# Routing in a two-layer mixture-of-experts kernel: slot order by one-hot matmuls and gathers, and the shared FFN in pieces

**Trace summary.** One profiled execution on the slowest core, in us unless ns is written; L12 is line 12 of the kernel. 1 busy time (PEld: TensorE's weight loads), 2 busy tenths in 40 slices (PEclk: granted clock), 3 DMA queues, 4 the chain that ended last, 5 costly groups with the idle time before them and its releaser, 6 DMA issues.

```text
span 479.1 us, 7580 instructions
## 1 busy us (share of the span) xinstructions
PE 400.1 (84%) x2440; PEld 319.0 (67%) x2441; DVE 211.8 (44%) x577; ACT 136.8 (29%) x344; POOL 120.6 (25%) x144
## 2 busy tenths in 40 slices
PE   8699999669807999999999998599995009999991
PEld 7588888555603667767767764468884009999991
DVE  2786888535503545445445441346654200122121
ACT  1112222212002243443343342254442003432420
POOL 0345556630660010000000000566510420112122
PEclk9999999757966999999999999869999557999997
DMA  8997750409222038010010000332992250786100
GB/s 263 362 400 267 280 228 1 155 23 369 85 77 87 22 73 190 27 39 22 22 44 22 22 22 13 110 103 87 330 409 100 60 155 1 280 313 239 40 8 21
DMA packets 20622, 64.31 MB, mean 134 GB/s; under 512 B 4105, under 2 KB 11324, under 8 KB 17524
## 3 DMA queue, kind: packets, MB, share of 16 engines
q1 hardware_dynamic: 13926, 50.76, 29.3%
q0 software_dynamic: 4768, 10.27, 7.9%
q10 hardware_dynamic: 1902, 2.94, 1.8%
HBM read 52.42 MB, written 11.99 MB: 134 GB/s over the span
## 4 chain that ended last, share of the span: by engine, by line
PE 73%; POOL 6%; DVE 6%; DMA 5%; issue 4%; ACT 2%; SPq 1%; POOLq 0%; DVEq 0%; ACTq 0%
PE psum L1267 14%; PE psum L1430 8%; PE psum L1441 7%; PE psum L1269 5%; PE psum L1280 5%; PE psum L1279 4%; PE psum L1134 4%; POOL rows_by_slot L552 3%; PE psum L1122 3%; PE psum L1176 3%; PE psum L1156 3%; PE psum L1382 3%; DMA x_sb<-in_x 3%; PE psum L1392 2%; PE psum L1199 2%
## 5 line engine op out<-in xcount | busy, mean ns | idle before, releaser
L1267 PE MATMUL psum<-wres,xgT 128*64 x192 | 88.0, 609 | 1.8 <-DVE xgT L979 1.4
L1269 PE MATMUL psum<-wt,xgT 128*64 128x512 f32 x192 | 87.6, 607 | 0.0
L566 POOL DMA_INDIRECT wres<-results_by_slot,slots x16 | 16.4, 1026 | 129.6 <-DMA results_by_slot<-y_sb 125.7
L1267 PEld LDWEIGHTS psum<-wres,xgT 128*64 128x64 f32 x192 | 25.5, 139 | 34.3 <-issue 33.1
L1279 PE MATMUL psum<-wres,hT 128*64 x192 | 44.1, 379 | 2.3 <-ACT hT L613 2.3
L1280 PE MATMUL psum<-wt,hT 128*64 128x256 f32 x192 | 44.1, 379 | 0.0
L785 DVE TENSOR_TENSOR h_sb<-h_sb,psum 128x256 f32<-128x256 f32 x48 | 20.2, 421 | 52.8 <-ACT h_sb L696 52.8
L1430 PE MATMUL psum<-wres 128*128 128x150 f32 x256 | 37.1, 306 | 0.7 <-DVE wres L1079 0.7
L1430 PEld LDWEIGHTS psum<-wres 128*128 128x128 f32 x256 | 36.0, 203 | 1.1 <-issue 0.9
L775 ACT ACTIVATE wres<-psum,b 128x150 f32<-128x150 f32 x64 | 24.6, 386 | 42.5 <-PE psum L1430 36.1
L984 DVE COPY wt<-wres 128x512 f32 x96 | 36.1, 420 | 0.7 <-issue 0.7
(11 more groups left out here) (180 smaller groups left out, 683.8 us busy)
## 6 DMA issues: line engine op xcount, KB each, us to landing
wres<-in_experts SPq DMA_DIRECT2D x8, 2304.0 KB, 9.1
wres<-in_w SPq DMA_DIRECT2D x16, 1024.0 KB, 8.0
wres<-in_ctx SPq DMA_DIRECT2D x10, 361.0 KB, 3.7
rows_by_slot<-consts POOLq DMA_DIRECT2D x1, 2409.4 KB, 16.4
wres<-rows_by_slot SPq DMA_DIRECT2D x8, 301.2 KB, 3.8
rows_by_slot<-consts POOLq DMA_DIRECT2D x1, 2048.0 KB, 8.7
xg<-rows_by_slot SPq DMA_DIRECT2D x16, 128.0 KB, 2.0
results_by_slot<-y_sb SPq DMA_DIRECT2D x16, 128.0 KB, 1.7
```

The costliest lines, as they stand in the source:

```text
L1267: mm(bank(j, rows=ROWS0), xgT[:, k * P:k * P + ROWS0], gu_part(off, k, j), start=k == 0, stop=k == KC - 1)
L1269: last = mm(bank(j)[ROWS0:P], xgT[:, k * P + ROWS0:(k + 1) * P], wt[j * KC + k][:, :], start=k == 0, stop=k == KC - 1)
```

**Old kernel.**

| what | value |
|---|---|
| median of three runs | 478.32 us (475.92 to 478.44) |
| the profiled execution's own time | 480.9 us |
| its span | 479.1 us |
| PE busy | 400.1 us, 84% of the span |
| VectorE, ScalarE, GpSimd busy | 211.8, 136.8, 120.6 us |
| mean granted TensorE clock | 0.904 of full speed |
| granted clock from 130 to 150 us, and from 370 to 392 us | 0.62 and 0.50 |
| PE busy from 130 to 150 us, and from 370 to 392 us | 5.81 of 20 us and 1.13 of 22 us |
| PE busy from 150 to 300 us | 146.31 of 150 us |
| all recorded waits of PE from 318 to 364 us | 2.0 us |
| ScalarE's load of an activation table at 115.52 us | 1.28 us |
| indirect scatters of stage A's rows: issue to landing, median | 2.7 us |
| indirect gathers of the expert results: issue to landing, median | 3.0 us |
| the 128-row load of a step: issue to landing, median | 2.0 us |
| the 150-row load of an expert: issue to landing, median | 3.8 us |

**Computes.**

```python
x = x + L0_xattn(_layernorm(x), ctx_1024)      # linear attention with softmaxed q and k
x = x + L0_ffn(_layernorm(x))
x = x + L1_xattn(_layernorm(x), ctx_1024)      # softmax attention
x = x + L1_ffn(_layernorm(x))

# L0_ffn: two experts for each token, and a shared FFN for all tokens
logits = normed @ router_w.T
probs = jax.nn.softmax(logits, axis=-1)
top_v, top_i = jax.lax.top_k(probs, 2)
gates = jax.nn.softmax(top_v, axis=-1)
comb = sum(one_hot(top_i, E) * gates[..., None], axis=1)
for e in range(E):
    out = out + comb[:, e, None] * _swiglu(normed, gate_up_w[e], down_w[e])   # width 768
out = out + _swiglu(normed, shared_gate_up_w, shared_down_w)                  # width 256

# L1_ffn: one expert for each token, at most C = 150 rows for each expert
pos = cumsum(onehot, axis=0)[chosen_e] - 1.0
kept = pos < C
buf = zeros((E, C, D)).at[chosen_e, pos_c].add(x_flat * kept)
h = gelu(buf @ w1 + b1)                                                       # width 1024
y = (h @ w2 + b2)[chosen_e, pos_c] * (chosen_p * kept)
```

**Patch.** The scatters by slot and both cleared buffers go. The rows are stored to DRAM in token order as soon as each batch has them (rows_of_layer0, rows_of_layer1). For each choice, VectorE makes one-hot rows of its place in the tile (64 wide) and of its tile (32 wide, times the token number); 32 small matmuls sum their products to the token number of each slot, and each step, or expert, gathers its rows by those numbers with an indirect DMA (16 of 128 rows in layer 0, 16 of 75 rows in layer 1). A slot with no token has a number out of bounds and is left as it is, zero or old.

The shared FFN's first half, before in two halves of 400 tokens after the logits, is cut into 8 pieces of 200 tokens by 128 columns. Six of them stand in the last beats of stage A, two after the logits. Its second half stands around the routing. The upper tiles' weights of the first step are copied before its rows are waited for. The first layer norm takes the batches in groups of 2, 2 and 4 where it took 2 and 6, with x loaded in three parts. In stage C the transposes of p, the scores and the transposes of xn4 change places in a beat.

```diff
+                after(sp, s.nrm_ready, n + 1)
+                sp.dma_start(xg_dram[n * TOK:(n + 1) * TOK, :], row(rows_sb, n)).then_inc(s.rows_stored, 16)
...
-            def load_rows0(i):
-                half = (s.xg_even, s.xg_odd)[i.half]
-                sp.dma_start(xg[i.half][:, :], xg_dram[ds(i.n * P, P), :]).then_inc(half, 16)
-
-            after(sp, s.scattered, 16 * TOPK * NB)
-            load_rows0(beat(0, 0))
-            load_rows0(beat(0, 1))
...
+                after(sp, s.xn4_made, n + 1)
+                sp.dma_start(xe_dram[n * TOK:(n + 1) * TOK, :], pay[:, n * PAY:(n + 1) * PAY]).then_inc(s.rows_stored, 16)
+            for e in range(NE - WB):
+                after(sp, s.down1_done, e + 1)
+                load_layer1(e + WB)
...
-            pool.wait_ge(s.zeroed0, 16)
-            pool.wait_ge(s.nrm_kept, NB)
-            for k in range(TOPK):
-                pool.wait_ge(s.slots_ready, k + 1)
-                for n in range(NB):
-                    nc.gpsimd.indirect_dma_start(
-                        out=xg_dram, out_offset=bass.IndirectOffsetOnAxis(ap=slots0[:, k * NB + n:k * NB + n + 1], axis=0),
-                        in_=rows_sb[:, n * C:(n + 1) * C], in_offset=None).then_inc(s.scattered, 16)
-            after(pool, s.down_done, 2)
-            clear(xe_dram, NE * CAP, NE * CAP // 10, s.zeroed1)
+            after(pool, s.nrmT_ready, NB)
+            for h in range(2):
+                nc.gpsimd.memset(xg[h][:, :], 0.0).then_inc(s.zero_pad, 1)
+            pool.wait_ge(s.zero_pad, 10)
+            pool.wait_ge(s.rows_stored, 16 * NB)
+            pool.wait_ge(s.index_ready, 1)
+            for n in range(STEPS):
+                after(pool, s.xg_transposed, n - 1)
+                nc.gpsimd.indirect_dma_start(
+                    out=xg[n % 2][:, :], out_offset=None, in_=xg_dram,
+                    in_offset=bass.IndirectOffsetOnAxis(ap=index0[:, n:n + 1], axis=0),
+                    bounds_check=NT - 1, oob_is_err=False).then_inc((s.xg_even, s.xg_odd)[n % 2], 16)
...
+            def gather_rows1(e):
+                after(pool, s.y1_ready, e - XB + 1)
+                for m in range(2):
+                    nc.gpsimd.indirect_dma_start(
+                        out=xe_part(e, m, 0, PAY), out_offset=None, in_=xe_dram,
+                        in_offset=bass.IndirectOffsetOnAxis(ap=tokens[:, 2 * e + m:2 * e + m + 1], axis=0),
+                        bounds_check=NT - 1, oob_is_err=False).then_inc(xe_in(e), 16)
...
+            def gate(i):
+
+                after(act, s.sh_up_done, i + 1)
+                after(act, s.sh_hid, i - 1)
+                nc.scalar.activation(sh_sg[i % 2], bank(i % 2, PW), ACT.Silu).then_inc(s.sh_silu, 1)
...
             act.wait_ge(s.centred, 1)
             nc.scalar.activation(be["exp"][:, :], be["cent"][:, :], ACT.Exp).then_inc(s.exponentials, 1)
+            for i in range(PIECES - 2, PIECES):
+                gate(i)
...
+            def shared_hidden(i):
+
+                p, g = i // KC, i % KC
+                after(dve, s.sh_silu, i + 1)
+                tt(sh_hT[:, g * NT + p * PW:g * NT + (p + 1) * PW], sh_sg[i % 2], bank(i % 2, PW, at=C), ALU.mult).then_inc(s.sh_hid, 1)
+
+            def shared_sum(n):
+
+                after(dve, s.sh_down_done, n + 1)
+                tt(row(x_sb, n), bank(SHARED_BANKS[n % 4], C, TOK), row(x_sb, n), ALU.add).then_inc(s.x1s_ready, 1)
...
+                    shared_hidden(0)
...
+                if t == NB + 1:
+                    shared_hidden(2)
+                if t == NB + 2:
+                    shared_hidden(3)
...
+                    after(dve, s.x2_in, 16)
+                    first_moments(2, 4)
+                if a == 1:
+                    first_norms(2, 4)
                     after(dve, s.x_in, 16)
-                    first_moments(2, NB)
-                if a == 1:
-                    first_norms(2, NB)
+                    first_moments(4, NB)
+                if a == 2:
+                    first_norms(4, NB)
...
+            for i in range(PIECES - 2, PIECES):
+                shared_hidden(i)
+            for n in range(2):
+                shared_sum(n)
...
-            nc.vector.tensor_copy(rank[:, :], bank(4, (NB + 1) * NE)).then_inc(s.rank_copied, 1)
-            dve.wait_ge(s.rank_copied, 1)
-            then(tt(split(over_edge[:, :], NE), each(rank[:, NB * NE:], TILES // 2), split(const("tile_edge"), NE), ALU.is_gt))
+            then(tt(split(pick12, TOPK), bank(4, NB * NE, TOK).unsqueeze(1).to_broadcast([TOK, TOPK, NB * NE]), split(hot12[:, :], TOPK), ALU.mult))
+            then(tt(split(over_edge[:, :], NE), each(bank(4, NE, P, at=NB * NE), TILES // 2), split(const("tile_edge"), NE), ALU.is_gt))
+            then(reduce(rank, by_choice(pick12), ALU.add))
             then(reduce(tiles_n[:, :], split(over_edge[:, :], NE), ALU.add))
+            then(tt(by_choice(beyond), each(rank, EDGES0), const("edges0", TOK).unsqueeze(1).to_broadcast([TOK, TOPK * NB, EDGES0]), ALU.is_ge))
             then(nc.vector.tensor_tensor_scan(tiles_scan[:, :], tiles_n[:, :], zero8[:, :], 0.0, ALU.add, ALU.add))
+            then(reduce(tile, by_choice(beyond), ALU.add))
             then(tt(first_tile[:, :], tiles_scan[:, :], tiles_n[:, :], ALU.subtract))
-            then(nc.vector.tensor_scalar(base_row[:, :], first_tile[:, :], float(ROWS0), None, ALU.mult))
-            then(tt(by_token("rows"), split(rank[0:TOK, 0:NB * NE], NB),
-                    base_row[0:TOK, :].unsqueeze(1).to_broadcast([TOK, NB, NE]), ALU.add))
-            for k, (hot, pick, slot) in enumerate((("hot1", "pick1", "slot1"), ("hot2", "pick2", "slot2"))):
-                then(tt(be[pick][:, :], be["rows"][:, :], be[hot][:, :], ALU.mult))
-                then(reduce(tb[slot][:, :], by_token(pick), ALU.add))
-                nc.vector.tensor_copy(slots0[:, k * NB:(k + 1) * NB], tb[slot][:, :]).then_inc(s.slots_ready, 1)
-
+            then(nc.vector.scalar_tensor_tensor(place, tile, -float(ROWS0), rank, ALU.mult, ALU.add))
+            then(tt(by_choice(pick12), by_choice(hot12[:, :]), first_tile[0:TOK, :].unsqueeze(1).to_broadcast([TOK, TOPK * NB, NE]), ALU.mult))
+            then(reduce(tilen, by_choice(pick12), ALU.add))
+            then(tt(tilen, tilen, tile, ALU.add))
+            then(tt(by_choice(tile_hot), each(tilen, TILES), const("halves_first", TOK).unsqueeze(1).to_broadcast([TOK, TOPK * NB, TILES]), ALU.is_equal))
+            tt(by_choice(places), each(place, ROWS0), const("count", TOK)[:, 0:ROWS0].unsqueeze(1).to_broadcast([TOK, TOPK * NB, ROWS0]),
+               ALU.is_equal).then_inc(s.onehots_ready, 1)
+            per_choice = tile_hot.rearrange("p (k n m) -> p k n m", k=TOPK, n=NB)
+            for k in range(TOPK):
+                tt(per_choice[:, k], per_choice[:, k], each(const("token", TOK), TILES), ALU.mult).then_inc(s.onehots_ready, 1)
...
+            after(dve, s.ids_done, 1)
+            nc.vector.tensor_scalar(index0[:, :], bank(7, STEPS), float(NT), None, ALU.add).then_inc(s.index_ready, 1)
+            for n in range(2, 6):
+                shared_sum(n)
...
+            then(tt(pick12[:, 0:NB * NE], be["hot1"][:, :], bank(4, NB * NE, TOK), ALU.mult))
+            then(reduce(pos, split(pick12[:, 0:NB * NE], NB), ALU.add))
+            then(tt(split(be["half"][:, 0:2 * NB], NB), each(pos, 2), const("edges1", TOK).unsqueeze(1).to_broadcast([TOK, NB, 2]), ALU.is_ge))
+            then(reduce(half, split(be["half"][:, 0:2 * NB], NB), ALU.add))
+            then(nc.vector.scalar_tensor_tensor(pos, half, -float(HALF), pos, ALU.mult, ALU.add))
+            then(tt(split(be["half"][:, 0:2 * NB], NB), each(half, 2), const("count", TOK)[:, 0:2].unsqueeze(1).to_broadcast([TOK, NB, 2]), ALU.is_equal))
+            then(tt(pick12.rearrange("p (n e m) -> p n e m", n=NB, e=NE), split(be["hot1"][:, :], NB).unsqueeze(3).to_broadcast([TOK, NB, NE, 2]),
+                    split(be["half"][:, 0:2 * NB], NB).unsqueeze(2).to_broadcast([TOK, NB, NE, 2]), ALU.mult))
+            hots1 = slot_hot.rearrange("p (n w h) -> p n w h", n=NB, w=2)
+            for w, value in enumerate((const("token", TOK), tb["top1"][:, :])):
+                last = tt(hots1[:, :, w], split(pick12, NB), each(value, 2 * NE), ALU.mult)
+            last.then_inc(s.onehots_ready, 1)
+            tt(split(places1, NB), each(pos, HALF), const("count", TOK).unsqueeze(1).to_broadcast([TOK, NB, HALF]), ALU.is_equal).then_inc(s.onehots_ready, 1)
+            after(dve, s.ids_done, 2)
+            nc.vector.tensor_scalar(tokens[:, :], bank(7, 2 * NE, HALF), float(NT), None, ALU.add).then_inc(s.index_ready, 1)
+            nc.vector.tensor_copy(slot_w[:, :], bank(7, 2 * NE, HALF, at=2 * NE)).then_inc(s.slots_ready, 1)
...
+                if t == NB:
+                    shared_up(0)
+                    shared_up(1)
+                if t == NB + 1:
+                    shared_up(2)
...
+                if t == NB + 2:
```

(123 more changed lines are left out.)

214 lines of the change are left out of this document (70 added, 144 removed).

**Estimate beforehand.** The prediction took TensorE to bound the kernel almost everywhere except two router-to-expert gaps. Gains of 9.5 us in layer 0, 7 us in layer 1 and half a microsecond in stage C led to 461 us, range 453 to 469.

**After the run.** The edit cost 1.0% of the run time.

The changed kernel takes 483.37 us, median of 16 runs (480.26 to 485.51), beside 478.38 us for the kernel before (475.92 to 482.91, 16 runs). The ratio is 1.010 with a 95% interval of 1.0071 to 1.013: it is slower by 1%, where 461 us had been forecast. The profiled execution has a span of 482.7 us, where before it was 479.1; the one of before was itself 2.5 us above its median (480.9 us), so the profiles differ by 3.6 us and the medians by 5.0.

What follows compares the result with a forecast made beforehand.

Steps and rivals of the forecast that it cites:

- two gaps only: Between each router and its first expert, where scatters set the time: 28 us after the ranks in layer 0, 19 in layer 1.
- The new order in stage C: Stage C's beat: a gain of half a microsecond, as TensorE waits only 2 us there.
- Layer 0, a gain of 9.5 us forecast: Layer 0 up to its first expert: shorter routing, earlier ranks, weights and x, less the costs, gain 9.5 us.
- The forecast's own terms: Layer 0: 20 us for 28, early weights 1 us, costs 3.5 us, earlier x 2 us, earlier ranks 1 us.
- VectorE's work from the ranks: Layer 0 routing: two hidden pieces, two sums and some 14 routing operations on VectorE, 8 us in all.
- The one-hot matmuls: Layer 0 routing: 64 recorded matmuls at 0.1 to 0.2 us each, 8 us.
- The gather with its landing: Layer 0, before the first expert: one index operation, one gather and its landing, 4 us.
- to save 1 us: Layer 0's first step: copying the first weights early saves 1 us more.
- The pieces of the shared FFN, with the table load: Layer 0, draining beats and router: pieces plus a 1.28 us table load cost an estimated 3.5 us together.
- the earlier x: Start of layer 0: saves about 2 us, where VectorE waited 2.38 us and did six rows at once.
- the fear named for them: Layer 0's draining beats: the pieces can hold up the last norm, within the 3.5 us estimated with the table load.
- Layer 1's routing, a gain of 7 us forecast: Layer 1, ranks to first rows: 12 us in place of 19, a gain of 7 us.
- The strongest rival: Expert loop: sixteen gathers behind VectorE's weight copies, 2 us per step, costs 32 us, ends at 493; any slowdown 0.04.

**Why the prediction was wrong.**

It had forecast 461 us, a gain of 17 us; measured was 483.37 us, a loss of 5.

**The main cause.** In layer 1's experts the rows are now gathered by an indirect DMA of GpSimd, asked for only when a buffer is free and two output scatters are issued, and that moment falls on the load of 2 MB of weights for a later expert. The second of its two gathers is issued 3.8 us behind the first scatter, and only 3.3 us before TensorE wants the rows (405.69 and 408.94). For two of the experts it lands after 7.0 and 7.5 us, TensorE waits 3.8 and 4.3 us for them, and after the waits the granted clock is 0.63 and 0.59, so that the next products cost 2.3 and 2.8 us more: 13.2 us. Without the colliding weight loads no gather took more than 3.1 us, no expert after the first waited, and the kernel took 470.0 us; with a fourth row buffer it took 469.1 us, though a gather still took 8.4 us. In the kernel before, the rows came by a plain load in the same queue as the weights, issued between two weight loads and 7.8 us before TensorE came to the rows (412.05 and 419.86), and it landed in 3.1 to 5.2 us. So it took both, the late request and the slow landing: either one taken away repaired the stage. The kernel before already showed the price: in stage C its last indirect gather of expert results, issued 1.6 us after the last of eight loads of 1 MB, landed after 8.0 us, and the median of 3.0 us for these gathers hid it.

The Trainium skill, DMA: Bandwidth & Descriptors, section "Queues, rings and completion order", states that a DMA engine goes round the queues that have work and finishes a whole packet of one before it turns to the next. The trace agrees as far as it goes: the gather and the weights are in different queues, and the gather lands after 7.0 to 7.5 us beside them, where it took at most 3.1 us without them; how the packets alternate no run here shows.

**The second cause.** In stage C ScalarE's copy of the transposed xn4, the rows that the router reads, was moved behind the exponential. The router's logits, which TensorE does first in its next beat, wait for that copy, and the exponential waits for the maximum of scores that now come at the end of TensorE's beat. TensorE stood idle for 1.46 us at the start of such a beat, a beat went from 6.38 to 7.66 us and the stage lost 6.5 us in the profile. With the copy alone moved ahead of the exponential the beat was 6.53 us and the kernel took 474.6 us; with the whole order put back, 474.7 us. By these medians each gives back more than the stage lost in the profile (8.8 and 8.6 us, or 7.8 and 8.3 when each is set against the kernel before on its own chip, for 6.5); why was not followed.

**The steps of the prediction, one by one.**

- The prediction took the change to act on two gaps only, those between a router and its first expert: this is the step that failed. The price of gathers was asked only for the gap before the first expert and, as the rival, for layer 0's expert loop. There they do no harm: 16 gathers with 9 us for each, and the loop grew by 0.7 us. The same replacement in layer 1's loop was left out of the sum. What mattered there is that 2 MB of weights move for each of the first four experts; in layer 0's loop no weights move.
- The new order in stage C was to give half a microsecond, as TensorE waits only 2 us there: wrong in sign. Few waits bound what a new order can gain, not what it can lose. What each engine's new order makes wait was not followed; it cost 6.5 us.
- Layer 0, a gain of 9.5 us forecast: 8.3 us in the profile. The forecast's own terms (8 and 1 less 3.5, then 2 and 1) add to 8.5 and not to 9.5, and that they come near the measured gain is in part luck, as they erred against each other. VectorE's work from the ranks (each choice's place among those of its expert) to the one-hot rows was priced at 8 us and took 6.2. The one-hot matmuls were priced at 8 us and took 2.64 us. The gather with its landing was priced with the index at 4 us; from the index operation to TensorE's first rows it took 6.6 us, as the gather's issue was recorded with 3.45 us beside the weight copies that had been moved ahead of it to save 1 us. From the ranks to the rows it was 15.5 us, not 20. The pieces of the shared FFN, with the table load, were priced at 3.5 us; the logits ended 5.6 us later than before although the earlier x had brought some 1.1 us by then (the last projection of the steady beats starts at 84.49 and not at 85.56), so they cost about 6.7 us. Three of them stood in front of the last transposes on TensorE for 6.9 us, at a granted clock of 0.63; the fear named for them, that they hold up the last norm, came true too (4.8 us), but TensorE was the later of the two. The table load ahead of the router's exponential, counted there with 1.28 us, ended at 115.97, when the exponential's input had been written at 115.83: it cost some 0.1 us. The earlier x was priced at 2 us and had brought 1.1.
- Layer 1's routing, a gain of 7 us forecast: 9.1 us. From the ranks to the rows it was 9.7 us, not 12: VectorE took 2.9 us for 3.3 forecast, the 16 matmuls 2.24 for 3, and from their end to TensorE's first rows it was 4.6 us for 5.5.
- The strongest rival had the right kind of cause, gathers that come late in an expert loop, in the wrong loop and with the wrong partner: not VectorE's copies but the weight loads. Of layer 0's sixteen gathers only the first was issued slowly, and the loop did not wait for the others.

With both losses repaired the kernel takes 460.2 us, 3.8% less than before. So the sum for the two gaps came out near the measured 17.4 us, though its terms did not; what was missing were the costs in the stages beside them. What the shared FFN's pieces cost or save as a whole was not tried alone and is read from the traces only.

**What to carry to other kernels.**

When a plain load in the weights' queue becomes an indirect DMA of another engine, look in every loop for what is on the DMA engines when it is issued, not only at its median landing time. Its longest landing in the trace of before can already tell (8.0 us here, for a median of 3.0), and so can the time between its issue and the first use. Here the waits of 4.3 and 3.8 us in an otherwise full stretch cost TensorE its clock too (0.59 and 0.63 after them), so the spare buffer was worth more than the waits alone: 14.3 us for one buffer of 4 KB a partition, for 8.1 us of waits. And when a beat is reordered, ask of every engine which of its results the next beat's first instruction needs; such a copy goes ahead of whatever waits for the last result of this beat.

**What the runs showed of the hardware that was not expected.**

The 64 recorded one-hot matmuls (100 rows, 64 columns of weights, 16 moving columns), alternating between the two halves of the output, took 2.64 us together: 41 ns each from start to start, although each is recorded with 209 ns, at a granted clock of 0.73 (128.2 to 131.0). The router's four with 100 columns took 0.44 us at a clock of 1.00 (at 85.35 us), 110 ns each; the 0.83 us that the forecast started from was measured at a clock of 0.50 (100 to 109.6 us in the kernel before).

The first gather of layer 0 was recorded with 3.45 us on GpSimd, the others with about 1.0 us. VectorE made six copies of 512 columns from 132.40 to 134.49 us meanwhile. Every run of the changed kernel's variants shows the same 3.45 us. In the kernel before, the first scatter also came after a long idle time of GpSimd (13.67 us), but with no such copies beside it, and took 1.11 us. The Trainium skill, SBUF — State Buffer, section "SBUF: two separate sides", says that a DMA issued from GpSimd has to wait for its descriptors while VectorE copies float32 within SBUF. The trace agrees: the copies, placed there to save about 1 us in the first step, run in the middle of the gather that the step waits for, and it is recorded 2.4 us longer than the others. No run here moved the copies.

Between exponential and Silu ScalarE loaded a table of 1.28 us each time: the pieces brought one ahead of the first Silu, at 91.91 us, while VectorE waited 3.94 us for that Silu, and others at 114.69 and 116.26 us on either side of the router's exponential. The load at 114.69 ran beside the logits and cost some 0.1 us.
